# Order of the last key blocks' transposes, copies and roundings, and of the context loads, in a gated cross-attention kernel with experts

### Which function is being tuned?

```python
x = x + tanh(g_xattn) * xattn(layernorm(x), ctx, Wq, bq, Wkv, bkv, Wp, bp)
x = x + tanh(g_ffn) * ffn(layernorm(x), ...)          # router, top 8 of 64 experts, a shared expert

def xattn(x, cond, ...):                               # 16 heads of 16; 6404 context rows
    q = (x @ Wq + bq).reshape(1, B * N, H, hd) * scale
    kv = (cond @ Wkv + bkv).reshape(1, -1, 2, H, hd)
    q = fq_sym(q, axis=-1)                             # round(x / s) * s, s = max|x| / 127
    k = fq_sym(k, axis=-1)
    v = fq_sym(v, axis=2)                              # one scale for all rows of a column
    attn = fq_unsigned(softmax(q @ k.T))               # round to 255 steps
    return (attn @ v) @ Wp + bp
```

### What does the change do?

- Blocks 11 and 12 are turned part by part: all tiles of the first part once kq is there, then of the second once kr is, then of the third once klo is. Before, each tile's three parts were turned together, once all three were there.
- Block 12 is turned after score chunk 2 of head 0; before, after chunk 3. ScalarE copies it after two of its four roundings; before, after three. ScalarE keeps the first pair of turned values between the third and the fourth rounding; before, after the fourth.
- Block 12's kint is one operation of VectorE; before, one for two tiles and one for the third.
- SyncE issues the loads of blocks 8 to 12 and of the small weights among the near copies of blocks 0 to 2; before, ahead of all near copies. It also issues block 10's store, in ScalarE's place.
- ScalarE centres `bp` before block 11's turned keys are taken and before block 12's values; before, after block 12's values.

```diff
--- before.py
+++ after.py
@@ -409,14 +409,13 @@
             sp.dma_start(x[:, :], io["x"]).then_inc(x_in, 16)
             sp.dma_start(wq[:, :, :], io["Wq"].rearrange("(k p) n -> p k n", p=P)).then_inc(q_in, 16)
             sp.dma_start(bq[:, :], io["bq"].broadcast_to([P, D])).then_inc(q_in, 16)
-            for c in range(4, NC):
+            for c in range(4, 8):
                 load(c)
-            for dst, src in ((wp[:, :, :], io["Wp"].rearrange("(k p) n -> p k n", p=P)),
-                             (bp[:, :], io["bp"].broadcast_to([P, D])),
-                             (gates[:, 0:1], io["g_xattn"].broadcast_to([P, 1])),
-                             (gates[:, 1:2], io["g_ffn"].broadcast_to([P, 1])),
-                             (router[:, :, :], io["router"].rearrange("(k p) n -> p k n", p=P))):
-                sp.dma_start(dst, src).then_inc(ffn_in, 16)
+            small = ((wp[:, :, :], io["Wp"].rearrange("(k p) n -> p k n", p=P)),
+                     (bp[:, :], io["bp"].broadcast_to([P, D])),
+                     (gates[:, 0:1], io["g_xattn"].broadcast_to([P, 1])),
+                     (gates[:, 1:2], io["g_ffn"].broadcast_to([P, 1])),
+                     (router[:, :, :], io["router"].rearrange("(k p) n -> p k n", p=P)))
             for c in range(NC):
                 if c == 8:
                     sp.wait_ge(q_taken, 1)
@@ -424,7 +423,17 @@
                         sp.dma_start(qT_d[:, :, part, :].rearrange("g p n -> p g n"),
                                      qturn[:, :, :]).then_inc(q_stored, 16)
                 near(c)
-                if c >= NC - 2:
+                if c == 0:
+                    load(8)
+                if c == 1:
+                    load(9)
+                    load(10)
+                    for dst, src in small:
+                        sp.dma_start(dst, src).then_inc(ffn_in, 16)
+                if c == 2:
+                    load(11)
+                    load(12)
+                if c >= NC - 3:
                     store(sp, c)
                 if c == 8:
                     sp.wait_ge(q_stored, 16 * PARTS)
@@ -665,22 +674,17 @@
                     t = c - 2 if c <= 3 else c - 1
                     if c != 3:
                         take_turned(t)
-                    store(act, t)
+                    if c < NC - 2:
+                        store(act, t)
                 if c == 5:
                     act.wait_ge(ffn_in, 16 * 5)
                     nc.scalar.activation(tgates[:, :], gates[:, :], ACT.Tanh).then_inc(tanhs, 1)
+                if c == NC - 2:
+                    act.wait_ge(xb_ready, 2)
+                    centre(bp[:, :], bp[:, :], KD)
                 if 6 <= c < 6 + KD:
                     centre(wpc[:, c - 6, :], wp[:, c - 6, :], c - 6)
-            act.wait_ge(xb_ready, 2)
-            centre(bp[:, :], bp[:, :], KD)
             take_turned(NC - 2)
-
-            act.wait_ge(vsteps, 3)
-            for n, (k, piece) in enumerate(((0, 0), (0, 3), (0, 1), (0, 2))):
-                if n == 3:
-                    take_turned(NC - 1)
-                out, values, inverse = rounding(k, piece)
-                nc.scalar.activation(out, values, ACT.Copy, scale=inverse).then_inc(v_rounded_act, 1)
 
             def keep_values(n):
                 act.wait_ge(v_turned, n + 1)
@@ -688,6 +692,19 @@
                 m = v_rows(t)
                 nc.scalar.copy(vwords[0:m, t:t + k, :].rearrange("p t d -> p (t d)"),
                                v_bank(n)[0:m, 0:k * D].bitcast(U32)).then_inc(v_kept, 1)
+
+            def round_values(k, piece):
+
+                out, values, inverse = rounding(k, piece)
+                nc.scalar.activation(out, values, ACT.Copy, scale=inverse).then_inc(v_rounded_act, 1)
+
+            act.wait_ge(vsteps, 3)
+            round_values(0, 0)
+            round_values(0, 3)
+            take_turned(NC - 1)
+            round_values(0, 1)
+            keep_values(0)
+            round_values(0, 2)
 
             def exp(u):
                 act.wait_ge(bias_ready, u + 1)
@@ -707,7 +724,7 @@
                     nc.scalar.copy(words[:, u % 2, 0:NC - 1, :].rearrange("p t q -> p (t q)"),
                                    pw[:, :, :].rearrange("p g n -> p (g n)").bitcast(U32)).then_inc(packed_taken, 1)
 
-            for n in range(3):
+            for n in range(1, 3):
                 keep_values(n)
             exp(0)
             for n in range(3, len(VPAIRS)):
@@ -838,7 +855,24 @@
                                      [t[:, b, k, 0:w] for t in (ctx_hi, ctx_lo)], start=(k == 0), stop=(k == KD - 1))
                 mm.then_inc(v_ready, 1)
 
+            def turn_parts(c):
+
+                b = c % 2
+                pe.wait_ge(turned_taken, c)
+                for part, (ready, count, rows) in enumerate((
+                        (kq_ready, c, split_view(kq, b)), (rest_ready, c + 1, split_view(kr1, b)),
+                        (parts_ready, c + 1, klo[b][:, :, :].rearrange("p i d -> p (i d)")))):
+                    pe.wait_ge(ready, count)
+                    for i in range(tiles(c)):
+                        for g in range(KD):
+                            mm = nc.tensor.transpose(pt[:, part, g, i * P:(i + 1) * P],
+                                                     rows[:, i * D + g * P:i * D + (g + 1) * P], identb[:, :])
+                mm.then_inc(turned_ready, 1)
+
             def turn_keys(c):
+                if c >= NC - 2:
+                    turn_parts(c)
+                    return
                 b = c % 2
                 pe.wait_ge(parts_ready, c + 1)
                 if c >= 1:
@@ -995,7 +1029,7 @@
                     if u == 1 and c == NSC - 1:
                         pe.wait_ge(near_in[(NC - 1) % 2], 16 * (NEAR * ((NC - 1) // 2 + 1) - 1))
                     scores(u, c)
-                    if u == 0 and c == 3:
+                    if u == 0 and c == 2:
                         turn_keys(NC - 1)
                     if NSC * u + c < len(VTURNS):
                         before = sum(VTURNS[:NSC * u + c])
@@ -1173,10 +1207,10 @@
                     kst.then(nc.vector.reciprocal(kinv[:, at], scale[:, at]))
                     if c == 1:
                         dve.wait_ge(k_first, 1)
-                    for i, j in (span,) if c == 1 else ((0, 2), (2, n)):
+                    for i, j in (span,) if c in (1, NC - 1) else ((0, 2), (2, n)):
                         nc.vector.tensor_tensor(heads(kint[:, i:j, :]), heads(pk[:, i:j, :]), last_axis(kinv[:, i * H:j * H], HD),
                                                 ALU.mult).then_inc(k_taken, 1)
-                dve.wait_ge(k_taken, taken_count(c, 1))
+                dve.wait_ge(k_taken, taken_count(c, int(c < NC - 1)))
                 if c >= 2:
                     dve.wait_ge(turned_ready, c - 1)
                 nc.vector.tensor_tensor(heads(kq[:, b, 0:n, :]), heads(kint[:, 0:n, :]), last_axis(scale[:, 0:n * H], HD),
```

### What does the profiler show before the change?

One profiled execution on the slowest core, in us unless ns is written; L12 is line 12 of the kernel. 1 busy time (PEld: TensorE's weight loads), 2 busy tenths in 40 slices (PEclk: granted clock), 3 DMA queues, 4 the chain that ended last, 5 costly groups with the idle time before them and its releaser, 6 DMA issues.

```text
span 285.6 us, 6283 instructions; the slowest of 8 cores (282.5 to 285.6 us)
## 1 busy us (share of the span) xinstructions
PE 260.4 (91%) x2488; PEld 199.5 (70%) x2488; DVE 247.5 (87%) x428; ACT 227.6 (80%) x240; POOL 215.7 (76%) x165
## 2 busy tenths in 40 slices
PE   7989999999999968878998888888888899999996
PEld 6778899888888846445555555545555698788884
DVE  4598886999988998999999999999999998987731
ACT  6645677577775478999999999999999899966641
POOL 6149998688888878899988888888888996742221
PEclk9999999999999999999999999999999999999999
DMA  5999556333344344678988844445400009998000
GB/s 129 278 361 309 74 154 174 110 112 110 112 138 140 110 119 125 120 106 180 199 184 195 207 94 88 86 90 88 86 2 0 2 2 265 317 322 344 0 0 21
DMA packets 22400, 39.66 MB, mean 139 GB/s; under 512 B 4193, under 2 KB 16882, under 8 KB 21746
## 3 DMA queue, kind: packets, MB, share of 16 engines
q1 hardware_dynamic: 15152, 32.22, 44.9%
q10 hardware_dynamic: 7218, 7.03, 7.6%
HBM read 29.10 MB, written 8.32 MB: 131 GB/s over the span
## 4 chain that ended last, share of the span: by engine, by line
DVE 45%; PE 43%; ACT 4%; POOL 4%; issue 2%; DMA 1%; DVEq 0%; POOLq 0%
DVE s L1244 38%; PE pk L791 10%; PE pacc L1102 5%; PE pt L850 4%; PE pv L85 3%; PE pv L86 3%; PE pv L87 3%; PE pgu L85 2%; PE pgu L87 2%; PE pgu L86 2%; ACT vint L683 2%; DMA h<-in_bkv 1%; PE po L982 1%; POOL kr L477 1%; POOL klo L480 1%
## 5 line engine op out<-in xcount | busy, mean ns | idle before, releaser
L1244 DVE TENSOR_SCALAR_CACHE_REDUCE s<-ps 128x1024 f32<-128x1024 f32 (+2 forms) x112 | 117.1, 1107 | 1.9 <-PE ps L937 1.2
L534 POOL TENSOR_SCALAR pT<-words 128x2048 bf16<-128x2048 uint8 (+1 forms) x56 | 87.4, 1579 | 8.4 <-ACT words L703 4.7
L696 ACT ACTIVATE e<-s,bias,sq 128x6404 uint8<-128x6404 f32 x15 | 85.9, 5728 | 2.1 <-POOL bias L513 1.3
L937 PE MATMUL ps<-kT,qT 128*128 128x512 bf16 (+2 forms) x208 | 62.0, 373 | 10.3 <-DVE s L1244 6.9
L982 PEld LDWEIGHTS po<-v,pT 128*128 128x128 bf16 (+1 forms) x832 | 26.5, 96 | 8.6 <-POOL pT L534 5.1
L477 POOL TENSOR_TENSOR kr<-kq 128x1024 f32<-128x1024 f32 (+1 forms) x13 | 24.3, 1871 | 10.7 <-DVE kq L1182 10.7
L467 POOL TENSOR_TENSOR ctx_lo<-vT,ctx_hi 128x1024 fp32r<-128x1024 f32 (+2 forms) x12 | 26.0, 2165 | 8.4 <-ACT ctx_hi L585 8.4
L937 PEld LDWEIGHTS ps<-kT,qT 128*128 128x128 bf16 x208 | 13.9, 97 | 25.4 <-DVE s L1244 22.2
L791 PE MATMUL pk<-wkv_hi,ctx_hi 128*128 128x256 f32 x94 | 27.5, 293 | 1.5 <-DVE ctx_lo L1129 1.2
L588 ACT COPY pk<-bk 128x512 f32<-128x512 f32 (+1 forms) x24 | 13.9, 580 | 18.7 <-DVE kint L1177 18.7
L982 PE MATMUL po<-v,pT 128*128 128x16 bf16 (+1 forms) x832 | 27.8, 170 | 1.0 <-POOL pT L534 0.3
(11 more groups left out here) (227 smaller groups left out, 625.7 us busy)
## 6 DMA issues: line engine op xcount, KB each, us to landing
w<-in_experts SPq DMA_DIRECT2D x16, 768.0 KB, 11.5
kT<-kT_parts SPq DMA_DIRECT2D x13, 600.4 KB, 6.4
vT<-in_ctx SPq DMA_DIRECT2D x11, 512.0 KB, 11.1
kT_parts<-turned ACTq DMA_DIRECT2D x11, 384.0 KB, 4.6
kT_parts<-turned ACTq DMA_DIRECT2D x11, 240.0 KB, 3.2
kT<-turned SPq DMA_DIRECT2D x36, 48.0 KB, 2.8
wkv<-in_Wkv SPq DMA_DIRECT2D x2, 256.0 KB, 5.4
vT<-in_ctx SPq DMA_DIRECT2D x2, 256.0 KB, 5.1
```

The costliest lines, as they stand in the source:

```text
L534: nc.gpsimd.tensor_scalar(*unpacking(u % 2, g), 1.0, 0.0, ALU.mult, ALU.add).then_inc(unpacked, 1)
L696: nc.scalar.activation(e8[:, u % 2, :], s[:, u % 2, :], ACT.Exp, bias=bias[:, u % 2:u % 2 + 1], scale=sq[:, u:u + 1], accum_out=sums[:, u: ...
L937: mm = nc.tensor.matmul(ps[:, piece_buffer(u, c), b - a:b - a + m], qT[:, u, :], kT[:, u % NEAR, b:b + m], start=True, stop=True)
L1244: nc.vector.tensor_scalar(s[:, j, a:a + w], ps[:, piece_buffer(u, c), 0:w], 1.0, None, ALU.mult, ALU.max, accum_out=smax[:, j, c:c + 1]).t ...
```

### How fast was the old version?

| | us |
|---|---|
| time, median of 3 runs | 286.15 (285.7 to 286.51) |
| profiled execution, its own time | 287.46 |
| profiled execution, span of the slowest core | 285.6 |
| spans of the eight cores | 282.5 to 285.6 |
| VectorE busy | 247.5 (87%) |
| TensorE matmuls busy | 260.4 (91%) |
| ScalarE busy | 227.6 (80%) |
| GpSimd busy | 215.7 (76%) |

### What was predicted before the run?

From the first scores on, VectorE was taken to bound the kernel. Terms of -0.88, +0.1 and -0.05 us summed to -0.83, about -0.85 us, giving 285.3 us, within 284.3 to 286.4.

### Faster or slower?

New time over old: 1.024, so slower.

| | before | after |
|---|---|---|
| time, median (executions) | 286.33 us (4, 285.7 to 298.61) | 293.11 us (4, 291.5 to 296.92) |
| ratio | 1 | 1.024, 95% interval 1.015 to 1.033 |
| profiled execution, its own time | 287.46 us | 291.5 us |
| spans of the eight cores in it | 282.5 to 285.6 us, median 282.95 | 285.7 to 289.7 us, median 286.85 |
| start of block 12's first reduction, median core | 96.8 us | 101.5 us |

What follows compares the result with a forecast made beforehand.

Steps and rivals of the forecast that it cites:

- the later loads and the moved stores lie in slack: Loads of blocks 8 to 12 and moved stores cost nothing; those blocks are needed more than 10 us after their issue.
- The rival: Small weights ahead of block 2's near copies delay ScalarE's key copies; TensorE slips about 1.5 us: 287.0 us; no separate chance.
- chance of 0.08 for slower: Probability given to a slower kernel, beside 0.46 for faster by over 0.3% and 0.46 for within 0.3%.
- The end of the stage: VectorE's line from block 12's quantisation into the first four score evictions; its changes were to sum to -0.83 us.
- the 0.88 us hole: VectorE's wait before the eviction at 111.47, behind ScalarE's copy of block 12's keys; should close: -0.88 us.
- the 0.37 us hole: VectorE's wait before the eviction at 109.37, behind block 12's transposes on TensorE; was to go.
- the +0.1 us of the sum: Moved block 12 transposes make the eviction at 107.77 wait some 0.45 us, while the 0.37 us hole goes: net cost.
- turning block 11 part by part buys nothing by itself: 16 of 24 transposes move about 1 us sooner, but the first scores wait for VectorE's kq of block 12: no gain.

### Why was the prediction wrong?

**What made the kernel slower.** The change takes the loads of blocks 8 to 12 and of the small weights out of the stretch until 30 us and puts them among the near copies. With this edit alone on the kernel before, the median span of the undisturbed cores (a mean granted clock of at least 0.975) was 288.95 us in place of 284.1; with it undone in the changed kernel it was 284.1, level with before on the same chip. So it is the main cause, worth 4.9 us on a typical core (6.0 on a second chip, against six cores of the kernel before). The way: from 36 to 60 us the DMA engines already carried the near copies and the stores, 137 GB/s at a share of 0.65. With the loads on top, on the slowest core (core 4), a near copy of 48 KB took 13.75 us to land, and the issue of two stores held ScalarE for 4.73 us in place of 1.5. ScalarE may not overwrite a buffer of turned keys before these transfers have read it, so its copy of block 4 began 9.9 to 13.7 us after that of block 3 (6.7 to 7.9 before), and its bias copies came late as well. TensorE, which waits for both, had been busy for all of 36 to 68 us on core 0 and was idle for 4.4 us of it; on core 4 it was idle for 3.7 us of 36 to 60 (1.8 before), its granted clock then averaged 0.63 from 60 to 68 us, and the key products of a block took 4.86 us there in place of 2.9. The metric shows more, 6.8 us, probably since how late the copies land differs from core to core and the slowest counts: 289.7 to 292.7 us in four executions after the change. What makes a transfer so late is open: from 49 to 54 us, while such a near copy was pending, the DMA engines stood at a share of 1.13 on core 3 and of 0.20 on core 4, and it landed 13.4 and 13.75 us after its issue. So the load of the engines cannot be all of it; the other candidate is the line of transfers issued ahead of it, and a spread of the same loads over more near copies did not help (288.35 us in place of 283.55).

**The step that failed** was "the later loads and the moved stores lie in slack", which put their cost at nothing. It rested on one row of one core: ScalarE's copy of block 2's keys on core 6 waited for the transposes alone. Core 6 was the slowest core and so the one that the page showed, but it was slow since it had started late, by about 3 us. On core 4 of the same execution, before the change, the same copy waited for a DMA:

```profile
42.06 1.44 ACT L616 COPY turned<-pt 128x1536 uint32<-128x1536 uint32 x1 [3.41 <-DMA kT_parts<-turned]
```

3.41 us for block 0's stores, and cores 3 and 5 waited 0.69 and 0.81 us for such transfers: on three cores of eight there was no slack even before. The prediction also asked whether each load would come in time for its own reader, which they all did (from 30 us on no engine waits for a load on any of the eight cores), and not what they would do to the other transfers of the stretch they were moved into.

**The rival came true, and was priced too low.** It said that small weights issued ahead of block 2's near copies would make ScalarE's key copies wait and TensorE slip by 1.5 us, for 287.0 us (285.3 and 1.5 are 286.8). That was the mechanism, but 1 MB of context loads stood in the same line, stores were held up as well, and the slip was some 4.7 us at block 12 on the median core. What the prediction counted was the time of the issues, about 6 us; it measured 4.2 us for the small weights and 6.1 us with blocks 9 and 10, and it did stand in the chain of waits. The transfer behind it, 13.75 us, cost more, and had no term. With the small weights issued behind block 2's near copies the kernel still took 287.25 us, where before had 282.3: they alone were not the cause. The chance of 0.08 for slower was far too small for a change that moves 2.8 MB of loads next to transfers on which the path waits.

The Trainium skill, page "DMA: Bandwidth & Descriptors", section "Issuing engines are not separate DMA queues", says that DMAs started by different engines run on the same 16 DMA engines and interleave. The trace agrees: the loads went through SyncE's queue and ScalarE's stores through another, and these were late too (the wait of core 6 before its copy of block 3, 1.25 us, was for a store).

**The end of the stage** was forecast to be 0.83 us shorter, by moving ScalarE's copy of block 12's keys and TensorE's transposes of it ahead. Where TensorE's clock stayed, it was 0.96 us shorter (12.61 us for 13.57 from block 12's first reduction to head 0's maximum): the 0.88 us hole closed, though that copy moved ahead of one rounding and not of two as the prediction says, the 0.37 us hole moved by one eviction and did not grow, so the +0.1 us of the sum was not there. But it was a gain on five cores of eight only. The step "turning block 11 part by part buys nothing by itself" was half the truth: the idle time of 0.94 us that TensorE had before block 11's transposes moved behind them, to 1.0 to 1.2 us right before the first scores. On core 0 it then ended 1.8 us before the end of the next idle time, of 0.84 us, where it had been 3.7 us; and on three cores the granted clock then fell to half for most of four microseconds, and the stretch took 14.25 us, 0.68 more than before. With the loads put back, another part of the gain was lost before ScalarE's copy of block 12, which needs the buffer that block 10's stores read: on eight of 14 cores ScalarE stood idle for 1.5 to 2.35 us before it although no engine held it up, and on one chip only two of eight cores had 12.61 us. By their times it is those stores, which the change moved to SyncE and the prediction also held to lie in slack; this was not tried by itself. So even without the moved loads the kernel is level with before (283.0, 284.1 and 283.3 us on three chips for 282.3, 284.1 and 283.55) and not 0.8 us faster. That the idle time is what takes the clock down was not settled: with 16 small products in the gap no clock fell on four undisturbed cores, but neither did it on eight without them on the same chip.

### What carries over to other kernels?

A transfer that comes in time for its own reader can still cost: before it is moved, look at what the DMA engines carry in the stretch it goes to, and which engine waits for those transfers to free a buffer. Look for slack on every core, not on the one that the page shows: here three cores of eight already waited, for up to 3.4 us, where the one shown waited for nothing of the kind. Loads issued early, while nothing on the path needs the DMA engines, cost about 5 us less here than the same loads later.

### What did the runs show of the hardware?

- The issue itself can become slow: two stores took ScalarE 4.73 us in place of 1.5 on core 4, and an engine that issues DMAs between its operations loses that time. It does not go with the load of the DMA engines at that moment: their share was 0.39 during these 4.73 us (and 0.94 from 36 to 44 us), while in the variant with the loads spread over more near copies the same issue took 1.55 us at a share of 1.33.
- The landing times of the transfers from `turned` on core 4 (24 to 75 us) grew from a median of 4.9 us to 6.4 us and from at most 10.6 us to 16.5 us, with 65 KB in 17.95 us (the router's load) as the extreme in the variant with the loads spread.
- On core 0 after the change TensorE's clock fell to half behind two idle times of 1.20 and 0.84 us, though it had been busy for 34.9 of the 35 us before (68 to 103 us). The clock fell so on three of eight cores with nearly the same timeline.
